# First batch of a fused decoder layer in another order: similarities, rounders, scalings and score waits

**Profile.** One profiled execution on the slowest core, in us unless ns is written; L12 is line 12 of the kernel. 1 busy time (PEld: TensorE's weight loads), 2 busy tenths in 40 slices (PEclk: granted clock), 3 DMA queues, 4 the chain that ended last, 5 costly groups with the idle time before them and its releaser, 6 DMA issues.

```text
span 235.3 us, 4072 instructions
## 1 busy us (share of the span) xinstructions
PE 216.1 (92%) x1380; PEld 157.7 (67%) x1380; DVE 183.9 (78%) x568; ACT 119.0 (51%) x211; POOL 94.6 (40%) x99
## 2 busy tenths in 40 slices
PE   7999997879989899799899999998998999999991
PEld 2554765736555568567656777875566999889980
DVE  6299689999989869999999889988965878562123
ACT  2444465789896871118965644667734411224100
POOL 8400037649045540432441526268292245122621
PEclk9999999999999999999999999999999999999999
DMA  4799100000000016000001060000000600006001
GB/s 136 248 356 307 62 8 14 24 0 3 0 3 5 19 29 202 0 0 3 1 24 28 0 221 29 0 1 0 3 0 20 207 22 1 3 24 223 4 0 45
DMA packets 12207, 13.39 MB, mean 57 GB/s; under 512 B 2445, under 2 KB 11418, under 8 KB 11674
## 3 DMA queue, kind: packets, MB, share of 16 engines
q1 hardware_dynamic: 12186, 13.13, 18.0%
HBM read 11.18 MB, written 1.09 MB: 52 GB/s over the span
## 4 chain that ended last, share of the span: by engine, by line
PE 45%; DVE 5%; ACT 4%; issue 3%; POOLq 0%; POOL 0%; ACTq 0%; DVEq 0%
PE MU L1319 11%; PE MG L1319 9%; PE MU L1332 4%; PE MG L1332 4%; PE AV L1276 3%; PE SA L1332 3%; PE ST L1261 3%; ACT wgu_expo_silu L636 2%; PE AV L1301 2%; PE SA L1242 2%; PE AV L1158 2%; DVE negm L898 2%; PE SA L1158 1%; PE AV L1352 1%; DVE work L823 1%
## 5 line engine op out<-in xcount | busy, mean ns | idle before, releaser
L470 POOL TENSOR_TENSOR wd_hid<-hid,cb 128x512 f32<-128x512 f32 x20 | 25.7, 1301 | 46.4 <-DMA cb<-comb_dram 25.2
L636 ACT ACTIVATE wgu_expo_silu<-ST,cexp 128x512 f32<-128x512 f32 x64 | 40.3, 687 | 8.0 <-PE ST L1261 8.0
L898 DVE TENSOR_REDUCE negm<-SA 128x2 f32<-128x512 f32 x64 | 41.0, 682 | 1.6 <-PE SA L1242 1.2
L664 ACT ACTIVATE wgu_expo_silu<-MG 128x512 f32<-128x512 f32 x20 | 12.0, 598 | 45.4 <-PE MG L1319 45.4
L417 POOL TENSOR_TENSOR qs<-qs,qm 128x512 f32<-128x512 f32 x11 | 14.0, 1272 | 48.7 <-DVE qm L869 39.5
L976 DVE TENSOR_TENSOR hid<-MU,wgu_expo_silu 128x512 f32<-128x512 f32 x20 | 13.8, 690 | 17.6 <-PE MU L1319 15.3
L1261 PE MATMUL ST<-qx,kmask 128*128 128x256 bf16 x128 | 23.0, 274 | 4.7 <-ACT wgu_expo_silu L636 2.8
L818 DVE MAX8 top<-work 128x8 f32<-128x256 f32 x72 | 26.7, 413 | 0.0
L823 DVE MATCH_REPLACE8 work<-top,work 128x256 f32<-128x256 f32 x64 | 25.7, 408 | 0.0
L447 POOL TENSOR_TENSOR rstd<-vare,halfneg 128x2 f32<-128x2 f32 (+1 forms) x16 | 10.2, 639 | 37.6 <-DVE vare L923 37.5
L1242 PE MATMUL SA<-kmask,qx 128*128 128x512 bf16 x64 | 21.9, 381 | 3.4 <-DVE negm L898 3.4
(11 more groups left out here) (212 smaller groups left out, 477.2 us busy)
## 6 DMA issues: line engine op xcount, KB each, us to landing
cb<-comb_dram SPq DMA_DIRECT2D x4, 1152.0 KB, 5.7
x_sb<-in_x_dram SPq DMA_DIRECT2D x2, 512.0 KB, 4.8
wgu_expo_silu<-in_L_ffn_w_gate_dram SPq DMA_DIRECT2D x1, 1024.0 KB, 8.7
wgu_expo_silu<-in_L_ffn_w_up_dram SPq DMA_DIRECT2D x1, 1024.0 KB, 8.7
wd_hid<-in_L_ffn_w_down_dram SPq DMA_DIRECT2D x2, 512.0 KB, 6.4
out_dram<-yo SPq DMA_DIRECT2D x8, 128.0 KB, 1.7
wqkv_avT_attn<-in_L_attn_W_qkv_dram SPq DMA_DIRECT2D x1, 512.0 KB, 5.1
kmask<-k SPq DMA_DIRECT2D x32, 16.0 KB, 1.8
```

The lines of the kernel that those rows point to most:

```text
L470: pool.tensor_tensor(hid[:, 2 * f:2 * f + 2, :], hid1[:, n % RING, :, :], weight, ALU.mult).then_inc(hid_done, 1)
L636: release(act.activation(expo[:, h % ER, :, :], src[:, :].rearrange("p (t s) -> p t s", t=QT), ACT.Exp, scale=cexp[:, 0:1]), ("st", b, h))
L898: release(dve.tensor_reduce(negm[:, t, h:h + 2], src[:, :].rearrange("p (h s) -> p h s", h=2), AX.X, ALU.max, negate=True), ("s", b, i))
```

**Timings so far.**

| | us |
|---|---|
| median of three runs | 237.1 (236.96 to 237.42) |
| the profiled execution, its own time | 237.15 |
| its span in the trace | 235.3 |
| TensorE busy | 216.1 (92%) |
| VectorE busy | 183.9 (78%) |
| ScalarE busy | 119.0 (51%) |
| GpSimd busy | 94.6 (40%) |

**Computes.**

```python
# attention, 16 heads of 16; act_quant(x): scale = max|x| / 448, q = (x / scale) as float8_e4m3
q8, q_scale = act_quant(q); k8, k_scale = act_quant(k); v8, v_scale = act_quant(v)
attn = softmax(q8 @ k8.T * (q_scale * k_scale) / sqrt(16)); a = (attn @ v8 * v_scale) @ W_out + b_out
x = layernorm(x + a)
# learned adjacency from ctx (4, 256, 64)
sim = sum over heads of (ctx @ Wq.T) @ (ctx @ Wk.T).T / 16
A = sigmoid(sim) * (sim >= its row's 76th largest); A = (A + A.T) / 2
x = layernorm(x + (1 - gamma) * x + gamma * A)          # x enters as adj_raw
# experts: top 2 of 8 (width 128) and one shared (256), gated
x = layernorm(x + routed(x) + sigmoid(x @ se_gate_w.T) * shared(x))
```

**Change tried.** On TensorE, the similarities of batches 2 and 3 move behind the first key scores, `values(0)` moves behind the product that spreads the scales, and the weights' transposes are spread over both; each key score is issued ahead of a query score. Query scores alternate the token tile within a pair of heads, and wait for the pair's keys and the half's queries alone. VectorE reads the last query-key peak from PSUM, ahead of ScalarE's copy. On VectorE and GpSimd the rounders and the grid steps get another order, and batch 2's keys are done ahead of its queries. The values' scaling of batch 1 and the keys' scaling of batch 2 move ahead of the end of batch 0's exponentials. Two top-k rounds of batch 1 move ahead of the experts. The gate's transposes move behind the projection, and the filling products go into another bank.

```diff
@@ -196,10 +196,9 @@
         plan(("cq", 1), "SA0")
-        plan(("sim", 2), "ST0")
-        plan(("sim", 3), "ST0")
         early = [("xt", 0), ("xt", 1), ("qk", 0), ("qk", 1), ("xt", 2), ("xt", 3)]
-        early += [("qk", n) for n in range(2, 8)] + [("v", n) for n in range(4)] + [("wt", n) for n in range(NWG)]
+        early += [("qk", n) for n in range(2, 8)] + [("v", n) for n in range(4)]
+        early += [("wt", n) for n in (0, 1, 2, 3, 8, 9)] + [("sim", 2), ("sim", 3)] + [("wt", n) for n in (4, 5, 7, 6)]
         for n, key in enumerate(early):
@@ -282,11 +281,12 @@
         amax_done, gmax_done = sem("amax_done"), sem("gmax_done")
+        last_peak = sem("peak_of_last_keys_read")
         scales_done = sem("scales_done")
...
         quantized = [sem(f"quantized_{n}") for n in "qkv"]
-        km_done = [sem(f"kmask_half{u}_written") for u in range(2)]
+        km_done = [sem(f"kmask_pair{hp}_written") for hp in range(HG // 2)]
         q_staged, q_moved = sem("queries_staged"), sem("queries_moved")
@@ -351,7 +351,7 @@
                     sp.dma_start(kmask[HD * hh:HD * (hh + 1), b % 2, hh:NH:HG, :],
-                                 k8[HD * hh:HD * (hh + 1), :, :]).then_inc(km_done[hh // 4], 16)
+                                 k8[HD * hh:HD * (hh + 1), :, :]).then_inc(km_done[hh // 2], 16)
 
@@ -410,8 +410,8 @@
 
-                if kind < 2 and b >= 2:
-                    pool.wait_ge(both_rounders_done, b - 1)
+                if kind < 2 and b > 2:
+                    pool.wait_ge(both_rounders_done, b - 2)
                 else:
@@ -435,8 +435,8 @@
                 else:
-                    for u in range(2):
-                        pool.wait_ge(km_done[u], 16 * 4 * b)
+                    for hp in range(HG // 2):
+                        pool.wait_ge(km_done[hp], 16 * 2 * b)
                     dst = k8[:, :, :]
@@ -471,8 +471,9 @@
             on_grid(1, 1)
+            pool.wait_ge(rounders_done[0], 2)
+            on_grid(0, 2)
             on_grid(1, 0)
-            on_grid(0, 2)
 
@@ -480,7 +481,9 @@
                 pool.tensor_tensor(x_sb[:, t, :], x_sb[:, t, :], bout[:], ALU.add).then_inc(bias_added, 1)
+            pool.wait_ge(rounders_done[1], 3)
             on_grid(1, 2)
+            on_grid(2, 1)
             def low_weights(first, last):
@@ -491,7 +494,6 @@
                 if b == 0:
-                    on_grid(2, 1)
                     inv_std(0, 1)
@@ -574,7 +576,7 @@
 
-                act.wait_ge(scales_done, 2 if kind < 2 else 3)
+                act.wait_ge(scales_done, 1 if kind < 2 else 3)
                 if b >= 1:
@@ -680,31 +682,45 @@
             for n in range(2, 8):
+                if n == 7:
+                    act.wait_ge(last_peak, 1)
                 qk_out(n)
...
                     tanh_sim(0)
-            values_out(0)
             similarities(1)
...
             scale_qkv(0, 0)
-            for n in range(1, 4):
-                values_out(n)
+            values_out(0)
+            context_q(1)
+            weigh_sim(0)
+            values_out(1)
             scale_qkv(1, 1)
-            context_q(1)
+            values_out(2)
+            values_out(3)
+            weights_out(0)
+            scale_qkv(1, 0)
+            weights_out(1)
+            weights_out(2)
+            scale_qkv(0, 2)
+            weights_out(3)
+            weights_out(8)
+            weights_out(9)
+            maxima_out(0, 0)
+            exponentials(0, 0, 2)
+            weights_out(4)
+            exponentials(0, 2, 3)
             similarities(2)
-            scale_qkv(1, 0)
+            exponentials(0, 3, 4)
             similarities(3)
-            weigh_sim(0)
-            for n in range(6):
-                weights_out(n)
-            scale_qkv(0, 2)
-            for n in range(6, NWG):
-                weights_out(n)
-            maxima_out(0, 0)
-            exponentials(0, 0, 6)
+            exponentials(0, 4, 5)
+            weights_out(5)
+            weights_out(7)
+            exponentials(0, 5, 6)
+            weights_out(6)
+            exponentials(0, 6, 7)
             maxima_out(0, 1)
-            exponentials(0, 6, 8)
+            exponentials(0, 7, 8)
             weights_out(NWG)
@@ -712,26 +728,25 @@
             exponentials(0, 12, 14)
-            weights_out(NWG + 3)
+            scale_qkv(1, 2)
+            scale_qkv(2, 1)
             exponentials(0, 14, NH)
+            maxima_out(1, 0)
             weights_out(NWG + 4)
-            gates_out()
-            scale_qkv(1, 2)
             attended(0, 1)
-            maxima_out(1, 0)
             scale_wout()
...
 
-                if second:
-                    scale_qkv(b + 2, 1)
-                    scale_qkv(b + 2, 0)
                 if b == 0:
...
                     attention_across(0)
+                    weights_out(NWG + 3)
                     exponentials(1, 2, 4)
+                    scale_qkv(2, 0)
                     maxima_out(1, 1)
+                    gates_out()
                     exponentials(1, 4, 8)
@@ -747,6 +762,9 @@
                 else:
+                    if second:
+                        scale_qkv(b + 2, 1)
+                        scale_qkv(b + 2, 0)
                     if nxt:
@@ -892,7 +910,7 @@
                 for i in range(first, last):
-                    g, t, hp = i // (2 * HG // 2), (i // (HG // 2)) % 2, i % (HG // 2)
+                    g, t, hp = i // (2 * HG // 2), i % 2, i // 2 % (HG // 2)
                     h = g * HG + 2 * hp
@@ -1023,18 +1041,23 @@
                 hf, kind, g = n // 4, (n // 2) % 2, n % 2
+                if n == 7:
+                    src = full(dve, ("qk", n))
+                    dve.tensor_reduce(amax[:, kind, 2 * hf + g:2 * hf + g + 1], src[:, :], AX.X, ALU.max,
+                                      apply_absolute_value=True).then_inc(last_peak, 1)
+                    break
                 m = abs_max(kind, 2 * hf + g, ("qk", n), qkraw[:, kind, g, hf * 512:(hf + 1) * 512])
...
             after(m)
+            dve.wait_ge(last_peak, 1)
             dve.tensor_reduce(amax3[:, 0:2], amax[:, 0:2, :], AX.X, ALU.max).then_inc(amax_done, 1)
...
             dve.tensor_scalar(gdiag[:, :], ident[0:2, 0:2], gmax[:, 0:1], None, ALU.mult).then_inc(gmax_done, 1)
-            m = abs_max(2, 0, ("v", 0), vraw[:, 0:2, :].rearrange("p t c -> p (t c)"))
             src = full(dve, ("mx", 1))
@@ -1044,27 +1067,29 @@
             quantize_first()
+            m = abs_max(2, 0, ("v", 0), vraw[:, 0:2, :].rearrange("p t c -> p (t c)"))
             m = abs_max(2, 1, ("v", 1), vraw[:, 2:4, :].rearrange("p t c -> p (t c)"))
             m = abs_max(2, 2, ("v", 2), vraw[:, 4:6, :].rearrange("p t c -> p (t c)"))
+            row_maxima(0, 0, 1)
             m = abs_max(2, 3, ("v", 3), vraw[:, 6:8, :].rearrange("p t c -> p (t c)"))
...
             dve.tensor_reduce(amax3[:, 2:3], amax[:, 2, :], AX.X, ALU.max).then_inc(amax_done, 1)
+            row_maxima(0, 1, 2)
             src = full(dve, ("mx", 2))
             release(dve.tensor_reduce(gmaxv[:, :], src[0:1, 0:P], AX.X, ALU.max), ("mx", 2))
-            rounders(1, 1)
+            row_maxima(0, 2, 3)
             src = full(dve, ("mx", 3))
...
             dve.reciprocal(inv3[:, 2:3], scale3[:, 2:3]).then_inc(scales_done, 1)
+            rounders(1, 1)
+            row_maxima(0, 3, 8)
+            split_maxima(0, 0)
+            rounders(0, 2)
+            rounders(1, 0)
+            row_maxima(0, 8, NSF)
+            split_maxima(0, 1)
             topk_rounds(0, 6, 7)
-            row_maxima(0, 0, 1)
-            rounders(1, 0)
-            row_maxima(0, 1, 9)
-            split_maxima(0, 0)
-            row_maxima(0, 9, 12)
-            rounders(0, 2)
-            row_maxima(0, 12, NSF)
-            split_maxima(0, 1)
             row_maxima(1, 0, 2)
@@ -1075,7 +1100,8 @@
             rounders(1, 2)
-            row_maxima(1, 11, 13)
+            rounders(2, 1)
+            row_maxima(1, 11, 12)
 
@@ -1084,13 +1110,13 @@
                     heads_out(0)
-                    row_maxima(1, 13, NSF)
+                    row_maxima(1, 12, NSF)
                     split_maxima(1, 1)
-                    rounders_of_queries_and_keys(2)
                     residual1(0)
...
                     norm2(0)
+                    rounders(2, 0)
                     topk_rounds(1, 0, 2)
@@ -1121,7 +1147,7 @@
                 if b == 0:
-                    topk_rounds(1, 2, cuts[2])
+                    topk_rounds(1, 2, 5)
                 if nxt and not second:
@@ -1143,7 +1169,7 @@
                     if b == 0:
-                        topk_rounds(1, (3, 4, 6, 7, 8)[f], (4, 6, 7, 8, 9)[f])
+                        topk_rounds(1, (5, 5, 6, 7, 8)[f], (5, 6, 7, 8, 9)[f])
                     elif second and f + 1 < NP2:
@@ -1226,17 +1252,17 @@
                 if first == 0:
-                    if b < 2:
-                        pe.wait_ge(quantized[0], 2 * (b + 1))
```

(91 more changed lines are left out.)

**Outcome.** Change in run time: +1.5%.

The changed kernel takes 240.37 us (median of 6 runs, 239.53 to 242.19) against 237.16 us of the kernel before in the same comparison (236.67 to 237.42): 1.0153 times as long, 95% interval 1.011 to 1.0195. The forecast was 234.2 us, in a range of 231.8 to 236.4. It is slower, and outside the range. Four of the six runs take 239.53 to 240.65 us with a mean granted clock of 0.990 to 0.992, two take 241.88 and 242.19 us with 0.983.

What follows compares the result with a forecast made beforehand. VectorE was taken to bound the first batch before its heads are normalised. Gains of 0.7, 1.0, 0.9 and 0.4 us less 0.1 summed to 2.9 us: 237.1 - 2.9 = 234.2 us, between 231.8 and 236.4.

Steps and rivals of the forecast that it cites:

- the sum of 2.9 us: Total gain forecast before the first batch's heads, from VectorE's idle time, slowed operations and earlier start: 237.1 to 234.2 us.
- The peak read from PSUM and the earlier scaling: Before the first scaling: last query-key peak skips ScalarE's copy (1.00 us idle), values' peak moves behind; net about 0.7 us.
- ScalarE's 0.38 us of idle time: At ScalarE's first scaling: it would no longer wait out 0.38 us for the exponent factor; within the 0.7 us net.
- The rounders' slowing beside GpSimd: VectorE before the heads: the rounder of 1.38 us beside GpSimd returns to 0.43 by pairing ahead of it; 0.9 us.
- the 0.88 us variance step: Behind the heads: the step should halve, as GpSimd has already put batch 2's keys on the grid; 0.4 us.
- Idle time of VectorE: First batch: finer waits on keys and queries start scores while peaks run; of 0.82 and 0.35 us, about 1.0 goes.
- One pair of rounders more and one row maximum less ahead of the heads: VectorE ahead of the heads: 0.43 us rounders for batch 2's keys enter, one row maximum leaves; costs 0.1 us.
- The strongest way to the other side: In-order ScalarE's added work stalls TensorE on banks, about 0.6 us six times; heads later, 238.0 us; slower: 0.10.

**Why the prediction was wrong.**

**The step that failed** is the one on which the sum of 2.9 us stood: that VectorE is the engine the rest queues behind all the way to the first batch's heads, so that its idle time would shrink by about 1.0 us and the heads would start earlier, and that what is exchanged on VectorE there (a pair of rounders more, one row maximum less) costs no more than its difference in length, 0.1 us. None of this held. From the first scaling to the first heads VectorE was idle 2.8 us before (busy 34.78 of 37.60) and 5.8 us after the change (34.62 of 40.40), and the heads start 0.78 us later. And most of the loss, 2.5 us, arises behind the heads' start, where the forecast added no wait.

**The main cause** of the slower kernel is one row maximum. The change does 12 instead of 13 of batch 1's row maxima ahead of the normalisation of batch 0's heads on VectorE. TensorE works its list in order; its fifteenth query score of batch 1 needs the PSUM bank that the thirteenth row maximum empties, and the transposes of the normalised heads, on which projection, residual and both norms hang, stand behind that query score. TensorE waited 1.46 us for it, and behind that wait ran at half clock. The transposes came 5.92 us behind the heads' first transposes instead of 2.20. With this row maximum alone put back, the changed kernel took 237.77 us instead of 240.37; with it alone moved in the kernel before, that one took 238.61 us instead of 236.87 (ratio 1.006, 1.004 to 1.008). It is shown from both sides.

**The 3.2 us divide roughly like this.** The wait itself is about 1.4 us: that is the effect in the kernel before (ratio 1.006, times 237), and the difference between the changed kernel with its gaps filled by idle products and that with the row maximum back, both in runs with a mean clock of 0.995 or more (238.87 and 237.47 us). About 1.2 us is the TensorE clock: TensorE was busy 0.39 us from 67 to 69.5 us, then the granted clock fell to 0.50 and came back only at 73 us, with the transposes of the normalised heads in between; with the gaps filled it did not fall there. The other 0.6 us stays with the row maximum put back (237.47 us, against 236.87 of before). These sizes rest on few runs. The profiles, read from the heads' first transposes to the second norm, give 12.10 us before, 13.60 with the row maximum moved in that kernel, 15.85 in the changed kernel, 14.21 with its gaps filled and 13.29 with the row maximum back. By them the wait is 0.9 to 1.5 us and the clock 1.6.

What stays in that stretch with the row maximum back, 1.2 us, holds another wait of 0.97 us: the fourteenth query score waits for the twelfth row maximum, and that stands behind the pair of rounders for batch 2's keys. With the rounders moved behind the heads this wait went, in the profile.

The miss is larger than the loss, 6.2 us from 234.2 to 240.4. The row maximum and the clock behind it account for 2.3 to 2.6 of it. The larger part is the forecast gain that did not reach the heads, and its cause is read from the traces, not shown by a run.

**Point by point:**

- The peak read from PSUM and the earlier scaling, forecast at 0.7 us net: right, in size too. From a pair of query-key peaks, where both orders are still the same, to the first scaling it is 6.48 us instead of 7.97, and with the values' peak of 0.69 us, which now stands behind it, taken off, 0.8 us is left. ScalarE's 0.38 us of idle time ahead of the scaling did not go, as the forecast had it; it now ends with the scales' inverse, earlier than the exponent factor.
- The rounders' slowing beside GpSimd (1.38 us for 0.43), forecast to go: it went. So did most of the 0.88 us variance step, now 0.23. The Trainium skill, page "SBUF — State Buffer", section "SBUF: two separate sides", has GpSimd and certain VectorE instructions lock a shared port pair for whole instructions; the slow steps of before and their going are what it would make of them, though no run here isolates the port.
- Idle time of VectorE, forecast to shrink: it doubled. The similarities and weight transposes that moved in between the first key scores keep TensorE busy 5.57 of 6 us from 44 to 50 us (4.71 before), and VectorE gets one row maximum of 0.69 us to do in 1.30: it is busy 4.01 us there instead of 5.69. Then, from 50 to 60 us, VectorE is busy 9.93 of 10 us, with a top-k round that had been put off among its work, and TensorE only 7.94, where it was 9.45. The exponentials start 5.2 us earlier (44.13 against 49.34), and the heads still no earlier. That TensorE's load paces the first stretch is read from the traces. Moving the two similarities ahead of it made VectorE's work there denser but cost 0.8 us more; issuing the key scores later changed nothing, so the key scores' place is not the cause.
- One pair of rounders more and one row maximum less ahead of the heads, booked as 0.1 us: this term held the loss. The difference of lengths was right; what the row maximum releases, and what the rounders hold up, was not asked. Moving the rounders back as well gained nothing (241.76 us): GpSimd, which waits for them, then does two grid steps late and ahead of the variance's root, for which VectorE waits 2.75 us.
- The strongest way to the other side, as forecast, was six stalls of 0.6 us of TensorE, waiting for ScalarE to empty its banks between the exponentials, a later start of the heads and 238.0 us. The heads do start later, and with the row maximum put back the kernel takes 237.8 us, near that number; but its mechanism is not the one seen. TensorE is the busy engine there, and it is VectorE that idles 0.6 us before three of its row maxima. The path behind the heads that made the kernel slower still was not named.

**What to carry to other kernels.**

When an instruction is moved past a latency chain, ask what it releases, not how long it is: here 0.6 us of work that was not on the path emptied a bank for an in-order engine whose next items were on the path, and that was worth about 1.4 us, and 2.3 to 2.6 with the clock that fell behind the wait. Filling an engine's idle time with work moved from elsewhere only helps if the engine it comes to has room there; the busy time by stretch of all engines together tells more of it than that of the busiest one. Profiles with the same order up to a stage began it up to 0.9 us apart here, so distances within a profile compare better than times from its start. And a tuned kernel with filling products has a clock to lose: each new wait of TensorE near a sparse stretch has to be priced with it.

**What was not expected of the hardware.**

- The granted clock fell without one long gap. In the changed kernel's profile the two waits were 0.94 and 1.46 us, with one query score between them. In the profile of the kernel with the row maximum back it fell between 54 and 55 us, where TensorE had been busy 0.65, 0.52 and 0.44 us in the three stretches of 1 us before (51 to 54 us); the same stretch of the changed kernel's profile is as sparse (0.39, 0.67 and 0.15 us busy) and kept 1.00. In these runs it lasted about 3 us at 0.50 each time.
- So one and the same kernel has two times. With the row maximum back, six runs took 237.05 to 237.90 us with a mean clock of 0.995 to 0.997, four took 239.4 to 239.7 us with 0.987 or 0.988. The kernel before, whose mean clock was 0.994 to 1.00 in all runs, spreads by 1.2 us only.
- What decides in a given run whether the clock falls at such a place was not tried. In the six profiles of the changed kernel and its variants the clock fell at 47 to 55 us in the three in which one early VectorE instruction, the same in all, began at 21.50 us or later. It kept 1.00 there in the three in which that instruction began at 21.25 us or earlier, though TensorE was no busier there (1.99, 2.00 and 2.58 of 4 us from 50 to 54 us, against 2.60 and 2.67 in the two in which the clock fell behind 54 us). Six profiles are too few to call that a cause.
